# Row maxima of attention scores: transposed by VectorE in 32x32 squares and put in row order through DRAM, instead of by TensorE and ScalarE

## The chip, the cores and the metric

The kernel runs on one core of a Trainium2 chip. A core has TensorE (matrix products, from on-chip memory into the accumulator banks of PSUM), VectorE, ScalarE and GpSimd (elementwise work and reductions; GpSimd does not touch PSUM here), and SyncE, whose queue SP issues the DMA transfers. The engines run side by side and wait for each other by semaphores; each works through its own list in order. The metric is the time on the device in microseconds (us); less is better. The profile names the engines PE (matrix products) and PEld (weight loads of TensorE), DVE (VectorE), ACT (ScalarE), POOL (GpSimd) and SPq (the queue of SyncE).

## The reference

Attention with rotary embedding, a residual sum, a layer norm, a linear layer with weights -1, 0 or 1, and a second residual sum and layer norm; 16 sequences of 512 rows with 128 features, 16 heads of 8.

```
xq, xk, xv = x @ wq.T, x @ wk.T, x @ wv.T            # (16, 512, 16 heads, 8)
xq, xk = apply_rope(xq), apply_rope(xk)
scores = einsum('bqhd,bkhd->bhqk', xq, xk) / sqrt(8)
probs = softmax(scores, axis=-1)
out = einsum('bhqk,bkhd->bqhd', probs, xv) @ wo.T
x = layernorm(x + out)
x = layernorm(x + x @ sign(weight).T)
```

All of it is in fp32. The change concerns the softmax: its row maximum over the keys, which is subtracted before the exponential.

## The kernel before

The work is cut into 64 stages: 16 sequences ("batches" in the code) times four groups of four heads. A stage has eight steps (four tiles of 128 rows times two pairs of heads), a step two matrix products of each kind (`h` is 0 or 1: the two heads of a pair lie in partitions 0 to 63 and 64 to 127). One loop counter, `at`, runs over all steps on every engine, and each engine's list is written by hand against it. The conditions `stage_at(at, slot, step)` and `batch_at(at, slot, step)` say at which `at` an operation of a stage or batch is placed: `stage_at(at, -1, 4)` is step 4 of the stage before. TensorE goes in blocks of four steps.

For each step TensorE computes the scores twice:

- `scores` (L502) puts scores with the queries on the partitions into `r_ps`, a ring of four banks. VectorE takes the negated row maximum of each bank (`score_maxima`, L781), one column of `neg_max` per product, 16 columns per stage. This runs `LEAD` = 16 steps, two stages, ahead of the second kind. The ring is shared with the other products that go to ScalarE: the projections (L528), the values (L533), the output projection (L546) and the last layer (L573). A bank is taken again when what was in it four uses before has been read.
- `shifted_scores` (L493) puts scores with the keys on the partitions into `t_ps`, a ring of three banks, and already has the maximum subtracted: the queries and keys lie in `qk_slot` as rows of bf16 parts, and three more rows (`MAX_ROW`) hold the negated maximum in three bf16 parts against rows of ones. ScalarE takes the exponential of each bank (L683), and `weighted_values` (L518) multiplies the result with the values into `o_ps`.

So the maxima, which VectorE leaves as columns (query on the partition), must come into rows (query along the free axis). Before the change this goes in four moves per stage:

1. GpSimd's `split_maxima` cuts the 16 columns into three bf16 parts, 48 columns (L891 to L897), at step 2 of the stage before the use.
2. TensorE transposes them against a bf16 identity, `ident_b`, into a bank of `t_ps` (`transposed_maxima`, L540), at step 4. For this the t ring has two kinds of use, `"maxima"` and `"shifted"`, listed by `shifted_uses`.
3. ScalarE copies the 48x128 result into `max_t` (L693).
4. SP issues two DMAs (L422) at step 5, which put the three parts of each half's 8 columns into rows 48 to 50 of the half's `qk_slot`. The first `shifted_scores` of the stage wait for them (`mrow_done`).

SP's other DMAs in a stage are four `gather` (L359), and in some stages six `spread` (L349, at step 1), `o_scr` (L411, at step 4) and those of the denominators (L386, L416, L434, L436).

Of the kernel before, what the change touches and what calls it, by code (L numbers as in the profile page):

```python
# [11 lines left out]
P = 128  # L12
HALF = P // 2
TILES = SEQ // P
# [14 lines left out]
MAXIMA = PAIRS * TILES  # L29
# [4 lines left out]
LEAD = 16  # L34
# [56 lines left out]
def maxima_at(at):  # L91
    return stage_at(at, -1, 4)


# [44 lines left out]
def shifted_uses():  # L139

    kinds = []
    for at in range(FIRST, LAST, BLOCK):
        if maxima_at(at) is not None:
            kinds.append("maxima")
        for step in range(at, at + BLOCK):
            if shifted_step(step) is not None:
                kinds += ["shifted", "shifted"]
    return kinds


# [13 lines left out]
def body(nc, x_t, wq_t, wk_t, wv_t, wo_rows, wo_last, den_rows, wf, rope_tab, ident_in, y_out):  # L164
# [6 lines left out]
    rcp_scr = nc.dram_tensor("rcp_scr", (HEADS, SEQ), fp32, kind="Internal").ap()  # L171

    with ExitStack() as ctx:
# [22 lines left out]
        ident_b = sb("ident_b", [P, P], bf16)  # L196
# [19 lines left out]
        neg_max = sb("neg_max", [P, 3, 2, PAIRS, TILES])  # L216
        max_rest = sb("max_rest", [P, 2, MAXIMA])
        max_parts = sb("max_parts", [P, 2, 3, MAXIMA], bf16)
        max_t = sb("max_t", [6 * MAXIMA, 2, P], bf16)
# [40 lines left out]
        gather_done = [sem(f"gather_done{n}") for n in range(SLOTS)]  # L260
        mrow_done = [sem(f"mrow_done{n}") for n in range(2)]
# [12 lines left out]
        maxima_full = sem("maxima_full")  # L274
# [8 lines left out]
        maxima_read = sem("maxima_read")  # L283
# [6 lines left out]
        s_read = sem("s_read")  # L290
        rcp_ready = sem("rcp_ready")
# [26 lines left out]
        SETUP_CONST, SETUP_ALL = 1, 8  # L318
        SIGN_STEPS = 5
        SPREAD = 3 * 16  # L320
        RING_KINDS, T_KINDS = ring_uses(), shifted_uses()
        RING_BEFORE, T_BEFORE = uses_before(RING_KINDS), uses_before(T_KINDS)
# [4 lines left out]

        def t_banks(kind):
            return iter([n % T_BANKS for n, k in enumerate(T_KINDS) if k == kind])
# [10 lines left out]
        def _(sp):  # L340
# [40 lines left out]
            for at in range(FIRST, LAST):  # L381
# [22 lines left out]

                if (m := stage_at(at, 1, 4)) is not None and m % 2 == 1 and m < STAGES - GROUPS:
# [59 lines left out]
        def _(pe):  # L465
# [13 lines left out]
            def t_bank(kind):  # L479
                n = next(t_uses)  # L480
                assert T_KINDS[n] == kind
                if n >= T_BANKS:
                    pe.wait_ge(p_ready if T_KINDS[n - T_BANKS] == "shifted" else maxima_read, T_BEFORE[n - T_BANKS] + 1)
# [518 lines left out]
```

## Time and profile before

| | |
|---|---|
| median of 3 runs | 719.79 us (718.35 to 720.86) |
| the profiled execution, its own time | 718.37 us |
| its span in the profile | 716.6 us |
| TensorE busy | 680.5 us (95%) |
| VectorE busy | 662.5 us (92%) |
| ScalarE busy | 606.5 us (85%) |
| GpSimd busy | 402.2 us (56%) |
| DMA queue q1, share of 16 engines | 40.3% |

The span is the stretch from the first to the last recorded instruction of the profiled execution. Busy time is the sum in which an engine had at least one instruction of its own running. An engine that is nearly always busy need not be what sets the end: for that the profile follows a chain back from the last instruction, at each step to what released it.

### The profile page before, as it was taken

What the parts mean: (1) busy time and instruction counts of PE and PEld (TensorE: products, weight loads), DVE (VectorE), ACT (ScalarE), POOL (GpSimd) and SP (SyncE); (2) the same over time, 40 slices, a digit from 0 to 9 for tenths busy, and PEclk for the clock granted to TensorE, in tenths of its full rate; (3) what the DMA queues carried; (4) which work ended last, traced back from release to release, by engine and by line L of the source; (5) the groups of instructions that cost most, each with busy time, mean ns of one, the idle gap of its engine ahead of it and who ended that gap; (6) DMA issues with size and microseconds to landing.
All of it is one profiled execution on the core that took longest, in us unless ns stands there. A gap on an engine that the chain in (4) does not pass through costs nothing.

```text
span 716.6 us, 14388 instructions
## 1 busy us (share of the span) xinstructions
PE 680.5 (95%) x4552; PEld 197.4 (28%) x4552; DVE 662.5 (92%) x1121; ACT 606.5 (85%) x1219; POOL 402.2 (56%) x688
## 2 busy tenths in 40 slices
PE   4799999999999999999999999999999999999996
PEld 1222222222222222222222222222223222222223
DVE  4599999999999999999999999999999999999935
ACT  1049899999998999998999999999999999989893
POOL 4175447384656747465674847567583856632323
PEclk9579999999999999999999999999999999999999
DMA  4615442535444352543445264444526344432101
GB/s 148 175 48 154 127 130 74 171 95 165 119 145 123 109 170 77 177 125 129 125 125 164 64 177 124 130 134 147 140 64 188 103 151 117 146 95 61 53 13 30
DMA packets 73397, 86.22 MB, mean 120 GB/s; under 512 B 15302, under 2 KB 49094, under 8 KB 73322
## 3 DMA queue, kind: packets, MB, share of 16 engines
q1 hardware_dynamic: 73322, 85.30, 40.3%
q8 instruction: 37, 0.61, 0.4%
q14 instruction: 38, 0.31, 0.2%
HBM read 38.83 MB, written 37.72 MB: 107 GB/s over the span
## 4 chain that ended last, share of the span: by engine, by line
PE 70%; DVE 20%; ACT 5%; issue 3%; DMA 1%; SPq 0%; POOL 0%; POOLq 0%; DVEq 0%; ACTq 0%
PE o_ps L518 27%; DVE neg_max L781 16%; PE r_ps L502 15%; PE t_ps L493 15%; ACT probs L683 5%; PE r_ps L573 4%; PE r_ps L533 2%; PE r_ps L546 2%; DVE sums L806 2%; PE t_ps L540 1%; PE r_ps L528 1%; DVE last_rcp L812 0%; DMA qk_scr<-parts 0%; DMA wq<-wq_t 0%; DMA qk_slot<-qk_scr 0%
## 5 line engine op out<-in xcount | busy, mean ns | idle before, releaser
L781 DVE TENSOR_REDUCE neg_max<-r_ps 128x1 f32<-128x512 f32 x1024 | 620.5, 678 | 26.7 <-PE r_ps L502 22.3
L683 ACT ACTIVATE probs<-t_ps 128x512 f32<-128x512 f32 x1024 | 539.9, 604 | 43.7 <-PE t_ps L493 34.4
L493 PE MATMUL t_ps<-qk_slot 51*128 51x512 bf16 x1024 | 301.6, 383 | 11.5 <-ACT probs L683 9.1
L502 PE MATMUL r_ps<-qk_slot 48*128 48x512 bf16 x1024 | 298.4, 388 | 12.4 <-DMA qk_slot<-qk_scr 8.1
L518 PE MATMUL o_ps<-probs,v_slot 128*32 128x512 f32 x2048 | 272.5, 604 | 0.0
L493 PEld LDWEIGHTS t_ps<-qk_slot 51*128 51x128 bf16 x1024 | 71.3, 93 | 205.7 <-ACT probs L683 193.5
L502 PEld LDWEIGHTS r_ps<-qk_slot 48*128 48x128 bf16 x1024 | 73.2, 94 | 168.0 <-issue 72.7
L872 POOL TENSOR_TENSOR rope_b<-qk_swap,cos_sin 128x512 f32<-128x512 f32 x30 | 38.2, 1274 | 64.4 <-DMA qk_swap<-qk_raw 64.4
L518 PEld LDWEIGHTS o_ps<-probs,v_slot 128*32 128x32 f32 x2048 | 40.4, 108 | 80.6 <-issue 78.7
L891 POOL CAST max_parts<-neg_max 128x16 bf16<-128x16 f32 x64 | 12.7, 198 | 73.8 <-DVE neg_max L781 73.6
L912 POOL TENSOR_SCALAR var<-sums 128x4 f32<-128x4 f32 x15 | 2.9, 193 | 79.0 <-DVE sums L806 79.0
L869 POOL TENSOR_TENSOR rope_a<-qk_raw,cos_sin 128x512 f32<-128x512 f32 x30 | 38.8, 1294 | 2.0 <-ACT qk_raw L701 2.0
L874 POOL TENSOR_TENSOR rope_r<-rope_a,rope_b 128x512 f32<-128x512 f32 x30 | 38.3, 1276 | 0.1
L950 POOL TENSOR_TENSOR sq<-z 128x512 f32<-128x512 f32 x30 | 31.2, 1039 | 9.4 <-ACT z L718 8.9
L943 POOL TENSOR_TENSOR x_mixed<-mixed,x_all 128x512 f32<-128x512 f32 x15 | 19.2, 1280 | 30.7 <-ACT mixed L712 30.7
L879 POOL TENSOR_TENSOR rope_rest<-rope_r,parts 128x512 f32<-128x512 f32 x30 | 34.8, 1159 | 2.4
L883 POOL TENSOR_TENSOR parts<-rope_rest,parts 128x512 bf16<-128x512 f32 x30 | 34.8, 1160 | 0.3
L701 ACT COPY qk_raw<-r_ps 128x512 f32<-128x512 f32 x30 | 17.6, 585 | 19.7 <-PE r_ps L528 19.1
L573 PE MATMUL r_ps<-w_x,x_mixed 128*128 128x256 f32 x120 | 33.9, 405 | 0.0
L806 DVE TENSOR_REDUCE sums<-sq 128x4 f32<-128x512 f32 x30 | 20.3, 675 | 7.4 <-POOL sq L950 7.4
L938 POOL TENSOR_TENSOR att_n<-att 128x512 f32<-128x512 f32 x15 | 19.1, 1272 | 10.7 <-DMA att<-rcp_scr 10.7
L573 PEld LDWEIGHTS r_ps<-w_x,x_mixed 128*128 128x128 f32 x120 | 20.3, 189 | 8.9 <-issue 6.4
(92 smaller groups left out, 399.6 us busy)
## 6 DMA issues: line engine op xcount, KB each, us to landing
qk_slot<-qk_scr SPq DMA_DIRECT2D x256, 96.0 KB, 2.5
qk_scr<-parts SPq DMA_DIRECT2D x32, 384.0 KB, 3.1
qk_scr<-parts SPq DMA_DIRECT2D x32, 256.0 KB, 3.2
qk_swap<-qk_raw SPq DMA_DIRECT2D x30, 256.0 KB, 3.8
o_scr<-o_sum SPq DMA_DIRECT2D x30, 256.0 KB, 2.0
x_all<-x_t SPq DMA_DIRECT2D x16, 256.0 KB, 2.8
qk_scr<-parts SPq DMA_DIRECT2D x32, 128.0 KB, 3.1
att<-o_scr SPq DMA_DIRECT2D x15, 256.0 KB
```

The lines of the kernel that those rows point to most:

```text
L493: pe.matmul(t_ps[:, bank, :], qk_slot[rows, m % SLOTS, 1, u, P * c:P * c + P], qk_slot[rows, m % SLOTS, 0, u, :], start=True, stop=True).t ...
L502: pe.matmul(r_ps[:, ring_bank("score"), :], qk_slot[rows, m % SLOTS, 0, u, P * c:P * c + P], qk_slot[rows, m % SLOTS, 1, u, :], start=True ...
L518: mm = pe.matmul(o_ps[32 * j:32 * j + 32, :], v_slot[:, m % V_SLOTS, c, j, :], probs[:, c, j // 2, j % 2, :], start=(c == 0 and m % 2 == 0 ...
L573: mm = pe.matmul(r_ps[:, bank, 2 * D * i:2 * D * i + 2 * D], x_mixed[:, ts], w_x[:, :, :].rearrange("p a d -> p (a d)"), start=True, stop= ...
L683: act.activation(probs[:, c, u, h, :], t_ps[:, next(shifted_banks), :], ACT.Exp, scale=SCALE).then_inc(p_ready, 1)
L781: dve.tensor_reduce(neg_max[:, m % 3, h, u, c:c + 1], r_ps[:, next(score_banks), :], AX.X, ALU.max, negate=True).then_inc(s_read, 1)
L806: dve.tensor_reduce(sums[:, ts, :].rearrange("p t a -> p (t a)"), sq[:, ts, :, :].rearrange("p t a d -> p (t a) d"), AX.X, ALU.add) \
L869: op = pool.tensor_tensor(rope_a[:, :], qk_raw[:, b % 2, side, :], cos_sin[:, 0, :], ALU.mult)
L872: op = pool.tensor_tensor(rope_b[:, :], qk_swap[:, b % 2, side, :], cos_sin[:, 1, :], ALU.mult)
L874: op = pool.tensor_tensor(rope_r[:, :], rope_a[:, :], rope_b[:, :], ALU.add)
L879: op = pool.tensor_tensor(rope_rest[:, :], rope_r[:, :], parts[:, side, 0, :], ALU.subtract)
L883: op = pool.tensor_tensor(parts[:, side, 2, :], rope_rest[:, :], parts[:, side, 1, :], ALU.subtract)
```

## The change

The route of the maxima is new; what is computed stays the same.

- `neg_max` has 32 columns per buffer (`MAX_COLS`), of which 16 are used, and is set to zero once at the start by VectorE. It has two buffers instead of three.
- VectorE transposes the whole 128x32 buffer in 32x32 squares (`turn_maxima`) into `max_turned`: partition 32 a + i then holds column i of the partitions 32 a to 32 a + 31. It does so behind the first maximum of the next stage.
- GpSimd splits `max_turned`, 32 columns, into the three parts, now in two buffers.
- SP writes the parts to a DRAM buffer, `max_scr`, at step 3, and at step 5 reads them back in row order into the same three rows of `qk_slot`, in pieces of 32 elements.
- TensorE's transpose, ScalarE's copy, `ident_b` and `max_t` are gone. The t ring holds shifted scores alone.

```diff
+MAX_COLS = 32
-def maxima_at(at):
-    return stage_at(at, -1, 4)
+    max_scr = nc.dram_tensor("max_scr", (2, MAX_COLS, P // MAX_COLS, 3, MAX_COLS), bf16, kind="Internal").ap()
...
@@ SP
+                if (m := stage_at(at, -1, 3)) is not None:
+                    sp.wait_ge(msplit, (m + 1) * MSPLIT_STEPS)
+                    if m >= 2:
+                        sp.wait_ge(mrow_done[m % 2], m // 2 * 32)
+                    sp.dma_start(max_scr[m % 2].rearrange("i a k j -> a i (k j)"), max_parts[:, m % 2, :, :].rearrange("p k j -> p (k j)")) \
+                        .then_inc(max_out_done[m % 2], 16)
...
                 if (m := stage_at(at, -1, 5)) is not None:
-                    sp.wait_ge(maxima_read, m + 1)
+                    sp.wait_ge(max_out_done[m % 2], (m // 2 + 1) * 16)
                     for h in range(2):
                         sp.dma_start(
                             qk_slot[HALF * h + MAX_ROW:HALF * h + QK_ROWS, m % SLOTS, 0, :, :]
-                            .rearrange("p u (t c) -> p (u t) c", t=TILES),
-                            max_t[3 * MAXIMA * h:3 * MAXIMA * h + 3 * MAXIMA, m % 2, :],
+                            .rearrange("k u (r j) -> k (u r) j", j=MAX_COLS),
+                            max_scr[m % 2, PAIRS * TILES * h:PAIRS * TILES * (h + 1), :, :, :].rearrange("i a k j -> k (i a) j"),
                         ).then_inc(mrow_done[m % 2], 16)
@@ TensorE
             def shifted_scores(step, h):
                 m, k = stage_of(step)
                 c, u = divmod(k, PAIRS)
-                bank = t_bank("shifted")
+                use = 2 * step + 1 - h
+                if use >= T_BANKS:
+                    pe.wait_ge(p_ready, use - T_BANKS + 1)
...
-            def transposed_maxima(m):
-                bank = t_bank("maxima")
-                pe.wait_ge(msplit, (m + 1) * MSPLIT_STEPS)
-                pe.transpose(t_ps[0:6 * MAXIMA, bank, 0:P // 2].bitcast(bf16),
-                             max_parts[:, :, :, :].rearrange("p h a m -> p (h a m)"), ident_b[:, :]).then_inc(maxima_full, 1)
@@ ScalarE
-                if (m := maxima_at(at)) is not None:
-                    act.wait_ge(maxima_full, m + 1)
-                    if m >= 2:
-                        act.wait_ge(mrow_done[m % 2], (m // 2) * 32)
-                    act.copy(max_t[:, m % 2, :], t_ps[0:6 * MAXIMA, next(maxima_banks), 0:P // 2].bitcast(bf16)) \
-                        .then_inc(maxima_read, 1)
@@ VectorE
-                if k == 0 and m >= 3:
-                    dve.wait_ge(msplit, (m - 2) * MSPLIT_STEPS)
                 for h in range(2):
+                    col = PAIRS * TILES * h + TILES * u + c
                     dve.wait_ge(s_full, 2 * step + h + 1)
-                    dve.tensor_reduce(neg_max[:, m % 3, h, u, c:c + 1], r_ps[:, next(score_banks), :],
+                    dve.tensor_reduce(neg_max[:, m % 2, col:col + 1], r_ps[:, next(score_banks), :],
                                       AX.X, ALU.max, negate=True).then_inc(s_read, 1)
+                    if k == 0 and h == 0 and m:
+                        turn_maxima(m - 1)
+
+            def turn_maxima(m):
+                dve.wait_ge(s_read, (m + 1) * 2 * STEPS)
+                if m >= 2:
+                    dve.wait_ge(msplit, (m - 1) * MSPLIT_STEPS)
+                dve.transpose(max_turned[:, m % 2, :], neg_max[:, m % 2, :]).then_inc(turned, 1)
@@ GpSimd
             def split_maxima(m):
-                maxima = neg_max[:, m % 3, :, :, :].rearrange("p h u t -> p h (u t)")
-                pool.wait_ge(s_read, (m + 1) * 2 * STEPS)
-                if m:
-                    pool.wait_ge(maxima_full, m)
+                part = lambda k: max_parts[:, m % 2, k, :]
+                pool.wait_ge(turned, m + 1)
+                if m >= 2:
+                    pool.wait_ge(max_out_done[m % 2], m // 2 * 16)
...
```

The order of the instructions changes at three places. On TensorE, at step 4 of a stage, between the last products of one block and the first of the next. Before (L502 are the scores, L493 the shifted scores, L533 the values):

```order
L502 MATMUL r_ps<-qk_slot 128x512 [waits s_read] x2
L493 MATMUL t_ps<-qk_slot 128x512 [waits p_ready]
L540 MATMUL t_ps<-ident_b,max_parts 48x128 [waits msplit,p_ready]
L533 MATMUL r_ps<-wv,x_all 128x128 [waits s_read]
L533 MATMUL r_ps<-wv,x_all 128x128 x3
L493 MATMUL t_ps<-qk_slot 128x512 [waits p_ready]
```

The same place of the change (L488 are the scores, L479 the shifted scores, L520 the values):

```order
L488 MATMUL r_ps<-qk_slot 128x512 [waits s_read] x2
L479 MATMUL t_ps<-qk_slot 128x512 [waits p_ready]
L520 MATMUL r_ps<-wv,x_all 128x128 [waits s_read]
L520 MATMUL r_ps<-wv,x_all 128x128 x3
L479 MATMUL t_ps<-qk_slot 128x512 [waits p_ready]
```

L540, with its waits for GpSimd's split and for a free t bank, is gone; nothing else moved.

On VectorE, over one stage and the start of the next, where before there were 16 maxima (L781) in a row:

```order
L781 TENSOR_REDUCE neg_max<-r_ps 128x1 [waits s_full,msplit]
L781 TENSOR_REDUCE neg_max<-r_ps 128x1 [waits s_full] x15
L781 TENSOR_REDUCE neg_max<-r_ps 128x1 [waits s_full,msplit]
```

In the change (L749 are the maxima, L758 the transpose):

```order
L749 TENSOR_REDUCE neg_max<-r_ps 128x1 [waits s_full]
L758 STREAM_TRANSPOSE max_turned<-neg_max 128x32 [waits msplit,s_read]
L749 TENSOR_REDUCE neg_max<-r_ps 128x1 [waits s_full] x16
L758 STREAM_TRANSPOSE max_turned<-neg_max 128x32 [waits msplit,s_read]
```

The transpose came in behind the first maximum of a stage, and the wait for the split moved from that maximum to it.

On SP, in a stage with an `o_scr` DMA, between two groups of gathers. Before:

```order
L359 DMA qk_slot<-qk_scr 48x1024
L411 DMA o_scr<-o_sum 128x512 [waits o_read]
L422 DMA qk_slot<-max_t 3x8x128 [waits maxima_read]
L422 DMA qk_slot<-max_t 3x8x128
L359 DMA qk_slot<-qk_scr 48x1024 [waits spread_q_done,t_full]
```

In the change (L342 are the gathers, L401 `o_scr`, L392 and L412 the new write and read):

```order
L342 DMA qk_slot<-qk_scr 48x1024
L392 DMA max_scr<-max_parts 4x32x96 [waits mrow_done1,msplit]
L401 DMA o_scr<-o_sum 128x512 [waits o_read]
L412 DMA qk_slot<-max_scr 3x32x32 [waits max_out_done1]
L412 DMA qk_slot<-max_scr 3x32x32
L342 DMA qk_slot<-qk_scr 48x1024 [waits spread_q_done,t_full]
```

A write waits for the split ahead of the `o_scr` DMA, and the two DMAs into `qk_slot` wait for that write instead of for ScalarE's copy.

## Rows read from the trace of the kernel before

**Rows 1.** The page: busy times, busy tenths of the DMA engines, chain by engine.

```profile
PE 680.5 (95%) x4552; PEld 197.4 (28%) x4552; DVE 662.5 (92%) x1121; ACT 606.5 (85%) x1219; POOL 402.2 (56%) x688
...
DMA  4615442535444352543445264444526344432101
...
PE 70%; DVE 20%; ACT 5%; issue 3%; DMA 1%; SPq 0%; POOL 0%; POOLq 0%; DVEq 0%; ACTq 0%
```

**Rows 2.** The chain through one batch: start us, us, what.

```profile
301.81 0.39 PE r_ps L502
...
305.49 0.17 PE t_ps L540
...
332.57 0.09 DVE neg_max L781
```

**Rows 3.** VectorE's timeline, that batch and one row before: start, us, what [idle before].

```profile
290.91 1.29 DVE L781 TENSOR_REDUCE neg_max<-r_ps 128x1 f32<-128x512 f32 x2 [0.34 <-POOL max_parts L891]
...
301.67 0.54 DVE L799 RECIPROCAL den_rcp<-den 128x64 f32<-128x64 f32 x1
302.13 4.80 DVE L781 TENSOR_REDUCE neg_max<-r_ps 128x1 f32<-128x512 f32 x8
307.14 9.65 DVE L781 TENSOR_REDUCE neg_max<-r_ps 128x1 f32<-128x512 f32 x16 [0.20 <-PE r_ps L502]
317.07 9.66 DVE L781 TENSOR_REDUCE neg_max<-r_ps 128x1 f32<-128x512 f32 x16 [0.28 <-PE r_ps L502]
...
332.57 1.29 DVE L781 TENSOR_REDUCE neg_max<-r_ps 128x1 f32<-128x512 f32 x2 [0.69 <-PE r_ps L502]
...
343.33 0.54 DVE L799 RECIPROCAL den_rcp<-den 128x64 f32<-128x64 f32 x1
```

**Rows 4.** ScalarE's copy of the maxima: busy us, mean ns | idle before.

```profile
L693 ACT COPY max_t<-t_ps 48x128 bf16<-48x128 bf16 x64 | 16.2, 253 | 0.0
```

**Rows 5.** Timeline of weight loads, an exp and a split in that batch.

```profile
303.40 0.09 PEld L502 LDWEIGHTS r_ps<-qk_slot 48*128 48x128 bf16 x1 [0.16 <-DVE neg_max L781]
...
305.42 0.10 PEld L540 LDWEIGHTS t_ps<-ident_b,max_parts 128*48 128x48 bf16 x1 [0.43 <-ACT probs L683]
...
310.64 2.56 ACT L683 ACTIVATE probs<-t_ps 128x512 f32<-128x512 f32 x5 [0.18 <-PE t_ps L493]
...
312.07 0.20 POOL L891 CAST max_parts<-neg_max 128x16 bf16<-128x16 f32 x1 [0.99 <-DVE neg_max L781]
...
312.91 0.22 POOL L897 TENSOR_TENSOR max_parts<-max_rest,max_parts 128x16 bf16<-128x16 f32 x1
...
320.45 0.09 PEld L493 LDWEIGHTS t_ps<-qk_slot 51*128 51x128 bf16 x1 [0.19 <-ACT probs L683]
```

**Rows 6.** The chain near the start.

```profile
48.67 0.24 PE t_ps L540
```

**Rows 7.** VectorE's timeline near the end: its smallest operations.

```profile
710.49 0.17 DVE L826 TENSOR_SCALAR last_var<-last_sums 128x2 f32<-128x2 f32 x1
710.57 0.16 DVE L828 TENSOR_SCALAR last_var<-last_sums 128x2 f32<-128x2 f32 x1
...
712.89 0.48 DVE L836 TENSOR_SCALAR y<-last_z,last_rstd 128x128 f32<-128x128 f32 x2
```

**Rows 8.** SP's timeline in that batch: start, us of issuing, what.

```profile
316.72 1.49 SPq L422 DMA_DIRECT2D qk_slot<-max_t  x2
...
329.89 4.08 SPq L349 DMA_DIRECT2D qk_scr<-parts  x6
...
337.09 1.48 SPq L422 DMA_DIRECT2D qk_slot<-max_t  x2
```

**Rows 9.** DMA issues: KB each, median us to landing.

```profile
qk_scr<-parts SPq DMA_DIRECT2D x32, 384.0 KB, 3.1
...
rcp_scr<-den_rcp SPq DMA_DIRECT2D x15, 32.0 KB, 2.1
```

**Rows 10.** The gathers into qk_slot (L359), least, median and greatest.

```profile
DMA to landing us min/median/max: 2.1/2.5/4.1
```

More of the change, by code:

```diff
@@ L136, in ring_uses @@
     return kinds
[L139 to L148, printed above, removed]
 def rope_table():
@@ L215, in body @@
         v_slot = sb("v_slot", [P, V_SLOTS, TILES, GH, 32])
[L216 to L219, printed above, removed]
+        neg_max = sb("neg_max", [P, 2, MAX_COLS])
+        max_turned = sb("max_turned", [P, 2, MAX_COLS])
+        max_rest = sb("max_rest", [P, MAX_COLS])
+        max_parts = sb("max_parts", [P, 2, 3, MAX_COLS], bf16)
         probs = sb("probs", [P, TILES, PAIRS, 2, SEQ])
@@ L260, in body @@
         gather_done = [sem(f"gather_done{n}") for n in range(SLOTS)]
+        max_out_done = [sem(f"max_out_done{n}") for n in range(2)]
         mrow_done = [sem(f"mrow_done{n}") for n in range(2)]
@@ L290, in body @@
         s_read = sem("s_read")
+        turned = sem("turned")
+        rows_clear = sem("rows_clear")
         rcp_ready = sem("rcp_ready")
@@ L317, in body @@
         FIRST_STEPS, ROPE_STEPS, MSPLIT_STEPS, NORM_STEPS = 7, 7, 4, 5
-        SETUP_CONST, SETUP_ALL = 1, 8
+        SETUP_CONST, SETUP_ALL = 1, 7
         SIGN_STEPS = 5
         SPREAD = 3 * 16
-        RING_KINDS, T_KINDS = ring_uses(), shifted_uses()
-        RING_BEFORE, T_BEFORE = uses_before(RING_KINDS), uses_before(T_KINDS)
+        RING_KINDS = ring_uses()
+        RING_BEFORE = uses_before(RING_KINDS)
         def ring_banks(kind):
             return iter([n % RING for n, k in enumerate(RING_KINDS) if k == kind])
-        def t_banks(kind):
-            return iter([n % T_BANKS for n, k in enumerate(T_KINDS) if k == kind])
         def rope_count(b, side, steps):
@@ L466, in _ @@
             uses = iter(range(len(RING_KINDS)))
-            t_uses = iter(range(len(T_KINDS)))
             read = {"score": s_read, "qk": qk_read, "value": v_read, "mixed": mixed_read, "dens": last_rcp_ready,
@@ L477, in ring_bank @@
                 return n % RING
[L479 to L483, printed above, removed]
-                return n % T_BANKS
             def shifted_scores(step, h):
@@ L492, in shifted_scores @@
                 rows = slice(HALF * h, HALF * h + QK_ROWS)
-                pe.matmul(t_ps[:, bank, :], qk_slot[rows, m % SLOTS, 1, u, P * c:P * c + P],
+                pe.matmul(t_ps[:, use % T_BANKS, :], qk_slot[rows, m % SLOTS, 1, u, P * c:P * c + P],
                           qk_slot[rows, m % SLOTS, 0, u, :], start=True, stop=True).then_inc(t_full, 1)
@@ L598, in _ @@
             for at in range(FIRST, LAST, BLOCK):
-                if (n := maxima_at(at)) is not None:
-                    if n == 0:
-                        pe.wait_ge(setup_g, SETUP_ALL)
-                        pe.wait_ge(rows_set, 2 * 16)
-                    transposed_maxima(n)
                 if (b := query_at(at)) is not None:
@@ L674, in _ @@
                 ring_banks("qk"), ring_banks("value"), ring_banks("mixed"), ring_banks("out")
-            maxima_banks, shifted_banks = t_banks("maxima"), t_banks("shifted")
             def exp(step, h):
@@ L682, in exp @@
                     act.wait_ge(pv_done, (m - 1) * TILES + c + 1)
-                act.activation(probs[:, c, u, h, :], t_ps[:, next(shifted_banks), :], ACT.Exp, scale=SCALE).then_inc(p_ready, 1)
+                act.activation(probs[:, c, u, h, :], t_ps[:, (2 * step + 1 - h) % T_BANKS, :], ACT.Exp, scale=SCALE).then_inc(p_ready, 1)
             act.wait_ge(first_v_full, 1)
@@ L791, in _ @@
                     score_maxima(step)
+                if at == STAGES * STEPS - LEAD:
+                    turn_maxima(STAGES - 1)
                 if first_dens_at(at):
```

21 lines of the change are left out of this document (10 added, 11 removed).

## The prediction

> **What bounds the kernel now.** I read the busy times first: TensorE 95%, VectorE 92%, ScalarE 85%, GpSimd 56% of the span [rows 1]. Shares so close together name no bound, so the chain that ended last comes next: 70% of it is TensorE, 20% VectorE, 5% ScalarE [rows 1]. Followed through one batch (four stages of eight steps), it has two stretches: from 301.81 it stays on TensorE, but for two hops to an exp and back, and from 332.57 on VectorE [rows 2], until just after the reciprocal of 343.33 [rows 3]. Then it returns to TensorE. A batch is 41.3 us long: VectorE's reciprocal for the denominators starts at 301.67 and again at 343.33 [rows 3], which is 41.66, and this batch has one wait of 0.69 where the one before has 0.34 [rows 3], 0.35 less. (That 0.34 is put down to GpSimd's split; it read the buffer two stages earlier, so I take it for the same wait for TensorE.)
>
> VectorE is nearly as full. Its 64 score maxima of a batch follow each other every 0.598 us (307.14 to 317.07 less the wait of 0.28, for 16, with about 0.08 of overlap lost at the wait), though each lasts 0.68 (two that follow each other take 1.29) [rows 3]. VectorE idles only in the TensorE stretch: 0.20, 0.28, once more 0.28 in the next stage, and 0.34 us [rows 3]. At each of them the overlap of 0.08 is lost as well, so VectorE has 1.10 + 0.32 = 1.42 us to give per batch, and no more.
>
> **What is removed.** The transpose of the maxima by TensorE (L540) stands on the chain at 305.49 with 0.17 us [rows 2], and so in three stages of the four. The fourth of the batch lies under VectorE's stretch, where it costs nothing. The freed time is real: after L540 come other matmuls (L533, L546, L573, by stage), which wait for a bank whose read VectorE ends well before. At the first of them that bank holds the fifth maximum of the run from 302.13, and 302.13 + 4 x 0.6 + 0.68 = 305.2, while L540 begins at 305.42 [rows 3, 5]. So the matmul behind it can move forward by the whole 0.17: -0.51 us per batch. At the two ends L540 is on the chain with 0.24 us [rows 6], three times in all: -0.7 us.
>
> The ScalarE copy of 0.253 us goes too [rows 4]. I cost it at nothing, because ScalarE stands before TensorE, not behind it, at the hops: it had waited for L493 just before the exp [rows 5]. Were it on the path in the three stages, -0.76 more per batch. The same holds for the t banks: the exps whose banks the shifted scores wait for are the same ones with L540 gone, as L540 waited for the third exp back itself.
>
> **What is added on VectorE.** One transpose of 128x32 fp32 per stage, behind the first maximum of the next stage. Its wait for the maxima is already met there, since one reduction lies between. The trace has none, so I bound it by what VectorE's small operations take of its stream. Two of 128x2 start 0.08 us apart; two of 128x128 take 0.48 together, duration about 0.28, so 0.20 apart [rows 7]. Between them 32 elements give 0.08 + 0.12 x 30/126 = 0.11. A transpose must gather its square before it can write; I take t = 0.12. Lower end 0.08; upper end 0.54, the reciprocal of 128x64 [rows 3].
>
> Here a rule speaks against the change. The timeline shows reductions of 0.68 that start 0.60 apart [rows 3]. The Trainium skill ("VectorE: DVE Perf Modes", section "The DRAIN you can't avoid") says that the next operation does not start until the pipe is empty. By that rule nothing overlaps; the trace disagrees for reductions, and no row here shows it for a transpose.
>
> Of the four transposes one falls in VectorE's stretch (at 333.2, behind the first maximum from 332.57): +t. The other three fall in the TensorE stretch and use up idle time: 1.42 of it, less the 0.51 by which TensorE comes sooner, leaves 0.91 for 3t = 0.36. One place is tighter. At 303.40 TensorE loads weights the moment that VectorE has read the second bank, and the load takes 0.09 [rows 5]. The matmul ahead of it keeps TensorE until about 0.2 after that, so about 0.09 is spare, and a transpose ahead of that read passes on t - 0.09 = 0.03 there.
>
> Per batch: -0.51 + 0.12 + 0.03 = -0.36 us. For 15 batches -5.4, with the ends -6.1.
>
> **What is added on SP and GpSimd.** GpSimd starts its four steps later by a maximum and the transpose (0.7 us), on 32 columns instead of 16, a few hundredths each. It had waited 0.99 us there and is 56% busy [rows 1, 5]. Then SP writes the parts to DRAM, waits, and reads them back in two DMAs of 96 pieces of 64 bytes. Stage by stage, with its neighbours on SP:
> - The stage with an o_scr DMA. The split runs from 312.07 to 313.13 [rows 5]; new end 312.07 + 0.7 + 1.1 = 313.9. The write lands 2.1 us later, as rcp_scr<-den_rcp does [rows 8, 9], at 316.0. The read can be issued then; before, the rows were issued at 316.72, since SP waited for ScalarE's copy [rows 8]. So the new route is 0.7 ahead of the old one. With 0.75 for the second issue and 2.1 to 2.5 to land [rows 8, 10] the rows are in at 319.3. TensorE wants them at 320.45 [rows 5].
> - The stage with six spread DMAs, 329.89 to 333.97, which the write now stands behind: issued at 334.0, landing by 336.1, or 337.1 if it takes the spread's 3.1. Before: 337.09 [rows 8, 9]. No later.
> The DMA engines are 2 to 6 tenths busy [rows 1], so 192 small pieces per stage find room. What would end the cover is a read that needs over 3.7 us to land (320.45 - 316.0 - 0.75) instead of 2.5; the slowest gather took 4.1 [rows 10]. Behind the waiting L493 then stand the scores, and behind these VectorE.
>
> **The rivals.**
> 1. *The transpose does not overlap.* By the rule above it costs its duration and the overlap that the reduction ahead loses: 0.16 to 0.17 for 128x2 [rows 7], 0.20 for 32 columns, plus 0.08: t = 0.28. Per batch -0.51 + 0.28 + 0.19 = -0.04: -0.6, with the ends -1.3. No change. For it: a wholly different data path; against it: all neighbours overlap. 0.13.
> 2. *The rows come late*, the other sign. The read of 64-byte pieces takes 4.1 to land [rows 10] in every o_scr stage (30 of them): 0.4 us late each, +12 us and the -6: 726. At 3.9 the +6 eats the gain; it decides from there on. For it: two more DRAM trips in series, SP in order. Against: the lead of 0.7 worked out above. 0.11. A t above 0.4 would be slower too: VectorE would bind everywhere at 4t - 1.42 per batch, t = 0.54 giving +0.74 and +11 us. 0.05.
> 3. *ScalarE and the t banks were on the path.* Then TensorE comes sooner by the copy as well, until VectorE has no idle left: -1.42 + 4 x 0.12 = -0.94 per batch, -14 and the ends, -15 us: 705. ScalarE waits for TensorE at the hops, which speaks against it. 0.08.
> 4. *The forecast*: 0.63.
>
> **How the numbers follow.** The profiled execution took 718.37 us, 1.8 beyond its span of 716.6; with -6.1 it would be 712.3. The median of the three runs shown is 719.79, so the predicted median is 713.7. The forecast alone spans t = 0.08 to 0.20: -8 to -3, 712 to 717. A measurement here tells about 0.3% (2.2 us) from no change. Faster: forecast and rival 3, 0.71. Same: rival 1, 0.13. Slower: rival 2 and the long transpose, 0.16. The range takes in part of rivals 3 and 2: 706 to 722.
>
> **What would show it.** Right: the transpose lasts about 0.2 us and the stream of maxima grows by 0.1 to 0.15 at it; the waits of 0.28 for L502 in mid-stage shrink to nothing or near, that of 0.34 at the start of the fourth stays; a batch is 40.9 to 41.0; no L493 waits for a DMA; ScalarE's busy time falls by 16 us. Wrong: maxima starting 0.28 or more late behind each transpose; L493 waiting for qk_slot from max_scr; a batch under 40.6, which would mean that the ScalarE copy or the t banks counted.

## The result, and the profile after

The changed kernel takes 715.18 us (median of 6 runs, 714.21 to 715.96) against 719.77 us (718.35 to 720.86, 6 runs) for the one before: a ratio of 0.9935, 95% interval 0.9924 to 0.9946, so 4.6 us less. The execution profiled took 715.29 us with a span of 713.5 us; before it was 718.37 and 716.6, so 3.1 us less.

The page after, for [rows 1]: busy times, the DMA engines' busy tenths and the DMA totals, the chain by engine.

```profile
PE 673.7 (94%) x4488; PEld 190.6 (27%) x4488; DVE 670.1 (94%) x1186; ACT 598.6 (84%) x1155; POOL 407.0 (57%) x687
...
DMA  4615451635445363554445264455526354432200
...
PE 61%; DVE 27%; issue 3%; ACT 3%; DMA 3%; SPq 1%; POOL 1%; POOLq 0%; DVEq 0%; ACTq 0%
```

TensorE lost 6.8 us of work, and VectorE gained 7.6 and is now as full as TensorE. ScalarE lost 7.9 us, not the 16 that the prediction took from [rows 4]: the 64 copies lasted 16.2 us, but in the trace before only 6.9 us of that lay beside no other instruction of ScalarE, and the engine's busy time counts what overlaps once. The share of VectorE on the chain rose from 20 to 27%, that of TensorE fell from 70 to 61%. DMA is on it with 3% in place of 1%; the place is shown below.

VectorE's timeline over one batch, for [rows 3] (L749 are the maxima, L758 the transposes, L779 the reciprocal):

```profile
301.63 0.54 DVE L779 RECIPROCAL den_rcp<-den 128x64 f32<-128x64 f32 x1
302.09 0.63 DVE L749 TENSOR_REDUCE neg_max<-r_ps 128x1 f32<-128x512 f32 x1
302.63 0.20 DVE L758 STREAM_TRANSPOSE max_turned<-neg_max 128x32 f32<-128x32 f32 x1
302.75 9.71 DVE L749 TENSOR_REDUCE neg_max<-r_ps 128x1 f32<-128x512 f32 x16
312.38 0.20 DVE L758 STREAM_TRANSPOSE max_turned<-neg_max 128x32 f32<-128x32 f32 x1
312.51 9.77 DVE L749 TENSOR_REDUCE neg_max<-r_ps 128x1 f32<-128x512 f32 x16
...
331.75 0.69 DVE L749 TENSOR_REDUCE neg_max<-r_ps 128x1 f32<-128x512 f32 x1 [0.29 <-PE r_ps L488]
332.35 0.20 DVE L758 STREAM_TRANSPOSE max_turned<-neg_max 128x32 f32<-128x32 f32 x1
...
342.60 0.54 DVE L779 RECIPROCAL den_rcp<-den 128x64 f32<-128x64 f32 x1
```

From reciprocal to reciprocal it is 40.97 us. Over the whole kernel a batch is taken as the sum of the medians of its four stages, each measured from its first maximum to that of the next stage (stages 8 to 59). That is 40.97 too, against 41.30 before: -0.335 per batch. The first stage of a batch here is the one behind the reciprocal, the fourth that of VectorE's stretch. The waits of 0.20 and 0.28 in mid-stage no longer show, but the timeline lists only waits above 0.15 us: the ninth maximum of a stage still starts 0.02, 0.14 and 0.11 us late in the first three stages (0.28, 0.36 and 0.36 before), counted against the usual 0.598 from start to start. The one of 0.34 at the head of the fourth stage is there with 0.29, now put down to TensorE, as the prediction had read it. A transpose lasts 0.20, and the maximum behind it starts 0.12 to 0.13 after it.

The chain of the same batch, for [rows 2]: start, us, what.

```profile
304.91 0.32 PE t_ps L479
...
305.44 0.00 PE t_ps L479
305.45 1.09 PE r_ps L520 x8
...
332.35 0.20 DVE max_turned L758
```

The 0.17 of the transpose on TensorE is gone between the shifted scores and the values (L520). The new transpose is on the chain once, in VectorE's stretch.

SP's timeline and the loads of the first shifted scores of two stages, for [rows 8] and [rows 5]. The first fence is SP's (start, us of issuing, what), the second that of the weight loads of L479:

```profile
302.64 1.19 SPq L384 DMA_DIRECT2D qk_swap<-qk_raw  x2
304.06 0.58 SPq L392 DMA_DIRECT2D max_scr<-max_parts  x1
...
307.27 0.63 SPq L412 DMA_DIRECT2D qk_slot<-max_scr  x2
...
313.81 0.56 SPq L392 DMA_DIRECT2D max_scr<-max_parts  x1
...
316.03 0.69 SPq L412 DMA_DIRECT2D qk_slot<-max_scr  x2
...
333.78 0.52 SPq L392 DMA_DIRECT2D max_scr<-max_parts  x1
...
336.14 0.71 SPq L412 DMA_DIRECT2D qk_slot<-max_scr  x2
```

```profile
310.52 0.09 PEld L479 LDWEIGHTS t_ps<-qk_slot 51*128 51x128 bf16 x1 [0.30 <-ACT probs L658]
...
320.20 0.09 PEld L479 LDWEIGHTS t_ps<-qk_slot 51*128 51x128 bf16 x1 [0.21 <-ACT probs L658]
```

In the stage with the `o_scr` DMA the write leaves at 313.81 (313.9 was expected) and the read at 316.03 (316.0 expected), 4.2 us ahead of the load at 320.20; before, the rows left 3.7 ahead of theirs (316.72 and 320.45, [rows 5, 8]). Behind the spread the read leaves at 336.14 in place of 337.09 [rows 8]. In stages 8 to 56 it leaves 4.9 to 5.9 us ahead of its use there, against 5.3 to 5.7. In these two stages the route through DRAM leaves about as much time as the old one did. The loads wait for an exp, not for a DMA. One stage the prediction did not name: where `qk_swap` is issued just ahead, 3.2 us pass from the write to the read, and the read leaves at 307.27 for a use at 310.5, 3.3 us ahead; before it was 4.0 (306.55 and 310.51 in the same views). Once in the steady part, in such a stage, that was too little. The read left at 471.62 and TensorE waited:

```profile
474.80 0.37 PE L479 MATMUL t_ps<-qk_slot 51*128 51x512 bf16 x1 [0.20 <-DMA qk_slot<-max_scr]
```

At the start it went wrong by more. The chain from 47 to 67 us, third stage (start, us, what):

```profile
47.60 0.13 DVE max_turned L758
...
51.45 1.17 POOL parts L862
...
52.64 0.39 SPq L332
...
56.01 3.15 DMA qk_scr<-parts
...
61.27 3.33 DMA max_scr<-max_parts
...
64.92 1.97 DMA qk_slot<-max_scr
...
67.02 0.37 PE t_ps L479
```

The second batch's rotary work on GpSimd stands behind the split, which now waits for a transpose. Its spread leaves at 52.64 (51.22 before), but 1.20 of these 1.42 us are a later first maximum, which is no part of the change (below); 0.22 are left for the transposes. The larger part is the way through DRAM: counted from the first maximum, the rows left SyncE after 37.3 us before (60.41), and now the write leaves behind spread and swaps after 36.9 (61.27) and the read only 3.3 us later (64.61). TensorE waits 1.11 us for the rows at 67.02. The list of waits has these two in the whole kernel, 1.3 us together.

### The profile page after: what moved, and what is told of

Same layout as the page of the kernel before. It is cut to its first block, busy times and chain, and to the rows that moved or that the text cites. A ratio compares the mean times of both kernels' runs of the same rounds, so it can differ in the third digit from the quotient of the medians.

```text
span 713.5 us, 14264 instructions
## 1 busy us (share of the span) xinstructions
PE 673.7 (94%) x4488; PEld 190.6 (27%) x4488; DVE 670.1 (94%) x1186; ACT 598.6 (84%) x1155; POOL 407.0 (57%) x687
## 4 chain that ended last, share of the span: by engine, by line
PE 61%; DVE 27%; issue 3%; ACT 3%; DMA 3%; SPq 1%; POOL 1%; POOLq 0%; DVEq 0%; ACTq 0%
PE o_ps L505 23%; DVE neg_max L749 22%; PE r_ps L488 15%; PE t_ps L479 12%; PE r_ps L554 4%; ACT probs L658 3%; DVE sums L786 2%; PE r_ps L520 2%; PE r_ps L527 2%; DMA max_scr<-max_parts 1%; DMA qk_scr<-parts 1%; DMA qk_slot<-max_scr 1%; SPq L332 1%; DVE max_turned L758 1%; DVE last_rcp L792 0%
## 5 line engine op out<-in xcount | busy, mean ns | idle before, releaser
L749 DVE TENSOR_REDUCE neg_max<-r_ps 128x1 f32<-128x512 f32 x1024 | 624.2, 679 | 16.7 <-PE r_ps L488 15.6
L488 PE MATMUL r_ps<-qk_slot 48*128 48x512 bf16 x1024 | 302.9, 389 | 15.5 <-DMA qk_slot<-qk_scr 9.5
L479 PE MATMUL t_ps<-qk_slot 51*128 51x512 bf16 x1024 | 304.4, 383 | 10.2 <-ACT probs L658 7.4
L479 PEld LDWEIGHTS t_ps<-qk_slot 51*128 51x128 bf16 x1024 | 71.0, 94 | 203.2 <-ACT probs L658 191.7
L488 PEld LDWEIGHTS r_ps<-qk_slot 48*128 48x128 bf16 x1024 | 72.6, 94 | 186.1 <-DVE neg_max L749 87.0
L870 POOL CAST max_parts<-max_turned 128x32 bf16<-128x32 f32 x64 | 13.4, 209 | 112.2 <-DVE max_turned L758 112.2
```

The costliest lines, as they stand in the source:

```text
L479: pe.matmul(t_ps[:, use % T_BANKS, :], qk_slot[rows, m % SLOTS, 1, u, P * c:P * c + P], qk_slot[rows, m % SLOTS, 0, u, :], start=True, sto ...
L488: pe.matmul(r_ps[:, ring_bank("score"), :], qk_slot[rows, m % SLOTS, 0, u, P * c:P * c + P], qk_slot[rows, m % SLOTS, 1, u, :], start=True ...
L749: dve.tensor_reduce(neg_max[:, m % 2, col:col + 1], r_ps[:, next(score_banks), :], AX.X, ALU.max, negate=True).then_inc(s_read, 1)
```

## The experiments

All intervals are at 95%. Line numbers shift by a few between kernels: in most of those below the scores are L490 instead of L488, and the shifted scores L481 instead of L479. "Batch" is the sum of medians defined above, 41.30 before and 40.97 after.

**Taking TensorE's transpose out of the kernel before.** `b_no_pe` keeps ScalarE's copy, from a constant tile. The wait of GpSimd's split for the transpose goes too:

```diff
-                if (n := maxima_at(at)) is not None:
-                    transposed_maxima(n)
...
-                    act.wait_ge(maxima_full, m + 1)
+                    act.wait_ge(msplit, (m + 1) * MSPLIT_STEPS)
...
-                    act.copy(max_t[:, m % 2, :], t_ps[0:6 * MAXIMA, next(maxima_banks), 0:P // 2].bitcast(bf16)) \
+                    act.copy(max_t[:, m % 2, :], ident_b[0:6 * MAXIMA, :]) \
```

> The kernel before without TensorE's transpose of the maxima and without its use of a t bank; ScalarE still makes a copy of the same shape at the same place, from a constant, so the shifted scores get a constant in place of the maxima. Theory of the prediction: the transpose is on the chain with 0.17 us in three stages of four, so a batch falls from 41.30 to 40.79 us, and the whole by about 8 us with the ends (ratio 0.989). Rival (ScalarE's copy or the t banks hold TensorE, and the transpose alone is hidden behind them): batch within 0.2 of 41.30, less than 3 us in all.

`b_no_pe_act` leaves that copy out as well and fills the tile once at the start:

```diff
-                    act.copy(max_t[:, m % 2, :], ident_b[0:6 * MAXIMA, :]) \
...
-                    sp.wait_ge(maxima_read, m + 1)
+                    sp.wait_ge(msplit, (m + 1) * MSPLIT_STEPS)
```

> The same without ScalarE's copy as well; the shifted scores get a constant in place of the maxima. Theory: the copy costs nothing, so batch and time equal those of the run that keeps it (batch 40.79, within 0.05). Rival: the copy is on the path in three stages, 0.25 us each, and the batch falls by up to 0.75 more, until VectorE has no idle left (39.9).

Measured: `b_no_pe` 714.94 us, ratio 0.9917 [0.9895, 0.9939], batch 40.87 (-0.434). `b_no_pe_act` 713.3 us, 0.9903 [0.9886, 0.992], batch 40.82 (another -0.049). VectorE's timeline of `b_no_pe`:

```profile
302.20 0.54 DVE L797 RECIPROCAL den_rcp<-den 128x64 f32<-128x64 f32 x1
302.66 24.27 DVE L779 TENSOR_REDUCE neg_max<-r_ps 128x1 f32<-128x512 f32 x40
327.09 4.87 DVE L779 TENSOR_REDUCE neg_max<-r_ps 128x1 f32<-128x512 f32 x8 [0.17 <-PE r_ps L500]
332.65 1.29 DVE L779 TENSOR_REDUCE neg_max<-r_ps 128x1 f32<-128x512 f32 x2 [0.69 <-PE r_ps L500]
```

Forty maxima now follow each other with no wait that the timeline lists, where before there were waits of 0.20 and 0.28 [rows 3]. VectorE isn't full, though: 39 x 0.598 + 0.68 is 24.00 us, and the row says 24.27. In the trace the ninth maximum of a stage still starts 0.11, 0.21 and 0.24 us late in the first three stages. By stage, first to fourth, the gain is 0.166, 0.150, 0.119 and 0: nothing in the stage of VectorE's stretch, as predicted. With the copy out as well the third stage gains 0.167 too, and no other stage changes. So the copy on ScalarE is worth 0.05 per batch, all of it in that one stage, 0.7 us in all; the 0.76 per batch of the rival is excluded. Both together give -0.484 of the -0.51 predicted, and 0.02 is missing in the second stage, unexplained.

In all the two runs took 4.7 and 6.3 us less than the kernel before, where 8 were expected of both. Their profiled executions reach the first maximum 1.5 to 1.6 us later than before, as the change's does by 1.2 (see the start, below). In that of `b_no_pe` TensorE's granted clock also stayed at its lower level until 53.4 us, where in the other twelve traces it rose at 46.3 to 49.0, and the third stage of the kernel took 11.32 us instead of 10.12 (stretch, busy time of TensorE, granted clock, DMA share and GB/s):

```profile
50.00:53.00 3.00, 3.00 (x8) 0.50 0.01 2
```

So of the 2.3 us between the two profiled executions 1.6 lie in the first eight stages, and most of it isn't the copy. Whether the unprofiled executions had the same start isn't known.

**Adding the transpose on VectorE alone.** `b_turn` is the kernel before with an idle transpose at the place of the new one:

```diff
                                       AX.X, ALU.max, negate=True).then_inc(s_read, 1)
+                    if k == 0 and h == 0 and m:
+                        dve.wait_ge(s_read, m * 2 * STEPS)
+                        dve.transpose(idle_out[:, m % 2, :], idle_in[:, :]).then_inc(turned, 1)
```

> The kernel before with a 128x32 transpose by VectorE added behind the first maximum of each stage, from an idle tile, read by nobody. Theory: 0.125 us of VectorE's stream each, of which one in four falls in VectorE's stretch and one passes on about 0.03: batch 41.30 + 0.15 = 41.45, +2.5 us in all. Rival (VectorE binds all through): 4 x 0.125 = +0.5 per batch, +8 us.

Measured: 721.44 us, ratio 1.002 [1.0006, 1.0034], batch 41.40 (+0.097). Its VectorE:

```profile
314.60 0.20 DVE L789 STREAM_TRANSPOSE idle_out<-idle_in 128x32 f32<-128x32 f32 x1
314.73 4.23 DVE L785 TENSOR_REDUCE neg_max<-r_ps 128x1 f32<-128x512 f32 x7
319.14 5.47 DVE L785 TENSOR_REDUCE neg_max<-r_ps 128x1 f32<-128x512 f32 x9 [0.18 <-PE r_ps L506]
```

All of the +0.097 lies in the stage of VectorE's stretch (11.219 to 11.313 us); the other three stages are within 0.002 of before. In these three the wait in mid-stage shrinks (0.28 to 0.18 in the row above) and takes the transpose in. The price is 0.09 net and not 0.125: the maximum behind the transpose starts 0.125 later, but the one after that follows in 0.566 us instead of 0.598. The "tight place", priced at 0.03, costs nothing here. The removal and the transpose together make -0.434 + 0.097 = -0.337 against -0.335 measured, but that agreement is luck: it leaves the copy out, with which it would be -0.386. The other way round, the changed kernel's batch is 0.148 longer than that of `b_no_pe_act`, which has neither TensorE's transpose nor the copy nor a transpose on VectorE: once TensorE comes sooner, the four transposes cost 0.15 and not 0.10.

**What the copy is worth in the changed kernel.** `a_act` puts an idle copy of 48x128 back on ScalarE at its old place:

```diff
+                if (m := stage_at(at, -1, 4)) is not None:
+                    act.wait_ge(msplit, (m + 1) * MSPLIT_STEPS)
+                    act.copy(idle_out[:, m % 2, :], idle_in[:, :]).then_inc(idle_done, 1)
```

> The changed kernel with a copy by ScalarE of the size and at the place of the one that the change took out (48x128 bf16, once per stage), of idle data. Theory: ScalarE has room, batch 40.97 to 41.02. Rival: the copy is on the path, batch 41.2 or more.

```profile
L672 ACT COPY idle_out<-idle_in 48x128 bf16<-48x128 bf16 x64 | 18.7, 292 | 0.0
```

Measured: 715.52 us, 0.9937 [0.9923, 0.9951], batch 40.99 (+0.02). With 18.7 us of work added on ScalarE, the batch grows by 0.02. So the copy that was worth 0.05 is worth 0.02 once VectorE carries its transposes.

**A second transpose, and another place.** `a_turn2` issues the transpose twice. `a_turn_early` issues it once, directly behind the last maximum of its own stage, with a bare wait for it:

```diff
                 dve.transpose(max_turned[:, m % 2, :], neg_max[:, m % 2, :]).then_inc(turned, 1)
+                dve.transpose(idle_out[:, m % 2, :], neg_max[:, m % 2, :]).then_inc(idle_done, 1)
```

```diff
-                    if k == 0 and h == 0 and m:
-                        turn_maxima(m - 1)
...
                     score_maxima(step)
+                    if step % STEPS == STEPS - 1:
+                        turn_maxima(step // STEPS)
```

> The changed kernel with a second transpose behind each. The batch of the changed kernel is 40.97. In it VectorE has only one wait left, 0.29 + 0.08 us, before the fourth stage. Theory of the prediction (idle not yet used up): one transpose in VectorE's stretch and one that is passed on at the tight place, +0.25 per batch: 41.22, +4 us. Rival (VectorE has become the bound over the three stages that had closed their waits): 4 x 0.125 less the 0.37 that is left = +0.13 to +0.5 per batch, the waits before the fourth stage gone.

> The changed kernel with each transpose directly behind the last maximum of its own stage, on whose completion it waits, everywhere. Theory: the wait for that maximum costs VectorE its overlap of 0.08 and the time of the semaphore, so each transpose takes 0.2 to 0.3 of its stream instead of 0.125; VectorE binds in three stages of the four, so a batch is 0.3 to 0.6 longer (41.3 to 41.6), less what is won at the start. Rival (VectorE has slack): batch 40.97 to 41.05.

Measured: `a_turn2` 720.16 us, 1.0005 [0.9993, 1.0017], batch 41.28 (+0.309 on the change); `a_turn_early` 718.37 us, 0.9982 [0.9971, 0.9993], batch 41.20 (+0.238). VectorE in the two, first `a_turn2`:

```profile
315.19 0.20 DVE L760 STREAM_TRANSPOSE max_turned<-neg_max 128x32 f32<-128x32 f32 x1
315.31 0.17 DVE L761 STREAM_TRANSPOSE idle_out<-neg_max 128x32 f32<-128x32 f32 x1
315.40 9.71 DVE L751 TENSOR_REDUCE neg_max<-r_ps 128x1 f32<-128x512 f32 x16
```

```profile
301.79 9.69 DVE L749 TENSOR_REDUCE neg_max<-r_ps 128x1 f32<-128x512 f32 x16
311.51 0.21 DVE L756 STREAM_TRANSPOSE max_turned<-neg_max 128x32 f32<-128x32 f32 x1
311.64 9.71 DVE L749 TENSOR_REDUCE neg_max<-r_ps 128x1 f32<-128x512 f32 x16
```

A second transpose takes 0.09 of the stream (315.31 to 315.40), and four of them, 0.36, cost 0.31: 0.09, 0.04, 0.09 and 0.09 by stage, near the upper of the two expectations (0.25, or 0.13 to 0.5). In the kernel before the first one cost its price in one stage of four; here the next one does in three. But VectorE doesn't bind throughout: the wait at the head of the fourth stage, which that rival expected gone, is still there with 0.31. VectorE's idle time per batch, 1.42 before, is about 0.7 in the change and 0.6 in `a_turn2`; what is left of it covers little. Which instruction hands the delay on in each stage isn't shown. In `a_turn_early` the transpose starts 0.03 after the last maximum has ended (301.79 + 9.69 = 311.48), where behind an unrelated maximum it starts 0.08 before that one's end (302.09 + 0.63 = 302.72, start 302.63). With 0.01 more behind it that is 0.13 lost four times a batch, 0.5. The wait at the head of the fourth stage takes in 0.23 of it (0.29 to 0.06), the small ones in mid-stage some more, and +0.24 is left, a little under the 0.3 to 0.6 expected. That the transpose stands behind the first maximum of the next stage is worth 3.7 us, 714.7 (`a_again`, beside it on the chip) against 718.37.

**How late the rows may come.** `a_wait7` and `a_wait6` hold the read of the rows back until TensorE has done seven or six of the eight steps of the stage before (the diff is that of `a_wait7`, the other has 6 for its 7):

```diff
                     sp.wait_ge(max_out_done[m % 2], (m // 2 + 1) * 16)
+                    if m:
+                        sp.wait_ge(t_full, 2 * ((m - 1) * STEPS + 7))
```

> The changed kernel, in which the read of the rows of a stage also waits until TensorE has finished the shifted scores of seven of the eight steps of the stage before. In the changed kernel's trace the rows are in 0.4 to 1.0 us before TensorE wants them in the stage with the spread DMAs and 1.5 to 4.2 us before in the others. Theory: with the read 1.3 us ahead of the use and 1.7 to 2.3 us needed, the rows come 0.4 to 1.1 us late in every stage, TensorE, and VectorE behind it, waits for them, and the time grows by 20 to 50 us. Rival (the cover is large, as the prediction had it: the banks and the exps still queued hide it): under 5 us more.

> The same with six of the eight steps: the read is 2.6 us ahead of the use. Theory: in time by 0.3 to 0.9 us in three stages of four, just in time or up to 0.1 late in the stage with the spread DMAs (latency 2.0 to 2.7 there): 0 to 2 us more than the changed kernel.

Measured: `a_wait7` 735.35 us, 1.0214 [1.019, 1.0238], batch 41.72, 20 us more than the change and at the lower edge of what was expected; `a_wait6` 722.32 us, 1.0033 [1.0014, 1.0052], batch 41.20. The chain of `a_wait6`:

```profile
311.33 0.26 SPq L414
...
311.64 2.04 DMA qk_slot<-max_scr
...
313.81 0.37 PE t_ps L481
```

And the waits for it in `a_wait6` and `a_wait7` (us in all, times, longest):

```profile
PE t_ps L481 <- DMA qk_slot<-max_scr: 13.6, 24, 2.4
```

```profile
PE t_ps L481 <- DMA qk_slot<-max_scr: 29.0, 31, 2.9
```

From the issue of the read to the matmul that waits for it it takes 2.5 us here, 2.1 to 2.9 in 50 of the 55 such places of the two kernels, and up to 3.6 in the rest. So six steps left no spare. `a_wait6` took 7 us more than the change, where 0 to 2 were expected: in its profile stages 8 to 59 take 5.9 more and the first eight 2.8. Part of both is the clock, which fell to its lower level behind waits of 2.44 and 1.69 us (at 67.4 and 357.6 us; the last section has the price, about 1.5 us each). In the change the lead is 5.5 us in the stages without any of these DMAs, 4.9 to 5.9 behind the spread, 3.3 (2.6 at the least) behind the swaps and 4.3 with `o_scr` alone. The rival of late rows is real as a mechanism. With the usual 2.5 us it would have needed the read to leave 0.8 us later in the stage with the swaps, and 1.8 us or more in the others; at 471.62 the read needed 3.2 us, and there the spare was used up.

**The start.** `a_again` is the changed kernel once more. `a_hold` makes GpSimd's first product of the second batch wait for VectorE's last cast of the first. `a_start` adds to it that the transposes of the first two stages stand behind the last maximum of their own stage:

```diff
                     pool.wait_ge(qk_read, (b - 1) * 2 + side + 1)
+                    if b == 1 and side == 0:
+                        pool.wait_ge(first_rope, 4 * FIRST_STEPS - 2)
```

```diff
-                    if k == 0 and h == 0 and m:
+                    if k == 0 and h == 0 and m > 2:
                         turn_maxima(m - 1)
...
                     score_maxima(step)
+                    if step in (STEPS - 1, 2 * STEPS - 1):
+                        turn_maxima(step // STEPS)
```

> The changed kernel as it is, once more, beside the three below on the same chip. Theory: batch 40.97 as in its first trace; the first maximum begins at 24.3 or at 23.2, whichever way the casts of VectorE and the first rotary product of GpSimd fall at 14.7 us. If that is chance from run to run, this trace may differ from the first by 1.1 us at the start and nowhere else.

> The changed kernel, in which GpSimd's first rotary product (rope_a of batch 1) waits until VectorE is past its last cast of batch 0, so that the two can't run at once. Theory: the cast that took about 1 us beside it takes 0.3 again, the first maximum begins at 23.2 instead of 24.3, and the time falls by 1.1 us; nothing else changes, as that product's result is not wanted before 34 us. Rival (the cast was slow for another reason): first maximum at 24.3 still.

> The same hold, and the transposes of the first two stages directly behind the last maximum of their own stage, where VectorE has 1.3 and 0.9 us to wait anyway. Theory: GpSimd's splits of stages 0 and 1 start 1.2 and 0.8 us or more sooner, the rotary chain of batch 1 and its DMAs with them, and the rows of stage 3 (the third write, at 61.3) are in time: stages 0 to 7 take 82.0 instead of 82.66, in all 1.1 + 0.7 less than the changed kernel, 713.4. Rival (GpSimd's wait was not what made those rows late): as the run with the hold alone.

Measured: `a_again` 714.7 us, 0.9933 [0.9913, 0.9953]; `a_hold` 713.78, 0.9919 [0.9903, 0.9936]; `a_start` 713.55, 0.9918 [0.9902, 0.9934], the fastest of the three and faster than both kernels. The intervals overlap, so the traces have to tell them apart. The cast and the product beside it, in the change and then in `a_again`:

```profile
14.74 1.55 DVE L738 CAST parts<-first_rest 128x256 bf16<-128x256 f32 x2
...
14.84 1.30 POOL L848 TENSOR_TENSOR rope_a<-qk_raw,cos_sin 128x512 f32<-128x512 f32 x1 [1.38 <-ACT qk_raw L670]
```

```profile
12.70 2.96 POOL L837 TENSOR_TENSOR wf_sign<-wf_pos,wf_neg 128x128 f32<-128x128 f32 x1
...
14.17 0.50 DVE L738 CAST parts<-first_rest 128x256 bf16<-128x256 f32 x2
```

The first maximum starts at 24.33 in the change, 22.63 in `a_again`, 23.13 before. In `a_hold`, whose two casts take 0.49, it starts at 22.73, but so it does in `a_again` without the hold; in both GpSimd was already held up at 12.7 to 12.9, so the hold's own effect isn't shown. Between first maximum and the ninth stage `a_start` takes 81.91 us against 82.66 in `a_hold`: -0.75, for 0.7 expected. Its third write leaves at 59.08 instead of 59.88, and no wait of L479 for a DMA is left.

## Why the prediction was right

**The gain of TensorE's transpose** was predicted as -0.51 per batch. Taken out alone it gave -0.434, in the three stages named and not in the fourth. This is the term that was most mis-sized. 0.05 of the missing 0.08 came with ScalarE's copy, in the third stage, so the 0.17 wasn't free of the copy there as the prediction had it. The banks that "VectorE ends well before" are no longer free in good time once the transpose is gone: in `b_no_pe` the weight loads of the projections, the values, the output projection and the last layer wait 12.5 + 6.0 + 5.5 + 6.0 = 30 us for VectorE's maxima, where before only the projections' waited, 5.8 us. That didn't cost the gain in the first and the third stage, which reach the whole 0.17, and whether it is behind the missing 0.02 of the second isn't shown.

**ScalarE's copy and the t banks** were costed at nothing. The copy was worth 0.05 beside -0.434, and 0.02 in the change. The rival with 0.76 per batch is excluded by two runs.

**The transpose on VectorE** was costed at 0.12 of the stream, and 0.12 to 0.13 is in the timeline, 0.09 net of the maximum behind. It was to cost its price once per batch and be swallowed three times, and `b_turn` shows just that with 0.097. The further 0.03 for a tight place was not found there. In the changed kernel the four cost 0.148 over `b_no_pe_act`, 0.095 of it in the fourth stage. That is the 0.12 + 0.03 of the prediction in size, by luck, since neither part is what was reckoned. The rule of the Trainium skill ("VectorE: DVE Perf Modes", section "The DRAIN you can't avoid"), by which the next operation waits for the pipe to empty, would have made it 0.28: the trace disagrees where the operations don't wait for each other (0.20 long, next one 0.12 behind its start). The same section says that a next operation that is not held starts earlier, which the prediction left out, and the trace agrees with that. Where the transpose did wait for the operation ahead, in `a_turn_early`, it started only after that one's end, and the change shrank from 4.6 us to 0.9 against its own run of before.

**The sum per batch** was -0.36, measured -0.335. By the parts taken out or added alone it would be -0.434 - 0.049 + 0.097 = -0.386, so the parts don't simply add up. The lower price of the copy in the changed kernel (0.02 instead of 0.05) is 0.03 of the difference; 0.02 stays unexplained.

**The ends** were to give -0.7. In the profiled executions the change has +1.20 before the first maximum, +0.38 in the first eight stages, -4.57 in stages 8 to 60 and -0.09 in what is left: -3.1 in all. The +1.20 is no part of the change, since the same kernel profiled again starts at 22.63, ahead of the old one. The +0.38 is: the third stage's rows come 1.11 late, because the write stands behind spread and swaps and takes its 3.3 us only then. Starting the first two splits sooner, as `a_start` does, is enough to undo it. The price of 0.7 for the ends was itself about right: without TensorE's transpose and the copy (`b_no_pe_act`) the first eight stages take 0.66 less and the end 0.30 less. What was put at nothing was the new route at the start. The prediction had looked at a stage with an `o_scr` DMA and at one with a spread, but not at the start, where spread, swaps and write stand in one queue. That the medians differ by 4.6 and not 3.1 fits the chance of that start, but the runs without a profile can't be split up in this way.

**The route through DRAM** was to leave 0.7 ahead of the old one in the `o_scr` stage (0.69 measured) and no later behind the spread (0.95 earlier, of which 0.8 is the stage itself, which begins that much sooner). The stage with the swaps was not looked at, and there it leaves 0.7 later. With 3.3 us against a usual need of 2.1 to 2.9 it held but for one stage of the steady part (0.20 us), with less to spare than the prediction had allowed for anywhere. So of its signs of being right, "no L493 waits for a DMA" failed twice, by 1.3 us together, and "ScalarE's busy time falls by 16 us" failed too.

## What to carry to other kernels

When two engines are within a few per cent of each other, price what an edit takes from the one in the stages where that one binds, and what it adds to the other only in the stages where the other binds; here that gave -0.36 per batch, and it held to 0.03, in part by luck. Such an edit spends idle time that hid it, and the next one of the same kind cost most of its price (0.31 of 0.36). Count idle time from start to start, since a timeline that leaves out short waits makes an engine look full. Take out together what is removed together: TensorE's transpose alone gave less than with the copy. Put a small operation that needs the last result behind one unrelated operation, and look at the prologue apart from the steady state: its queues hold together what later stages keep apart.

## What the runs showed of the hardware

**VectorE and GpSimd hold each other up.** Two casts of 128x256 that take 0.48 to 0.50 us took 1.55 when a GpSimd product of 1.30 started 0.10 after the first of them. In the thirteen traces of this case, five (the change, `b_no_pe`, `b_no_pe_act`, `b_turn`, `a_wait7`) have this slow pair at 14.7 to 15.2 us, and their first maximum starts at 24.2 to 24.7; the other eight start at 22.6 to 23.2. In five of these eight the same two meet a little later and it is the product that is held up, 2.00 us instead of 1.27, while the casts keep their 0.48. In the other three a GpSimd product of 0.45 took 2.96 at 12.7 to 12.9, beside a row of VectorE's operations that read two SBUF operands or cast. The Trainium skill ("SBUF — State Buffer", section "SBUF: two separate sides") tells of a port pair that the two engines share and of which the first to start keeps the other out for the whole instruction. The trace agrees with a lock rather than with shared bandwidth: the casts end at 16.29, just after the product's end at 16.14.

**The clock fell after a late read.** Time, busy time of TensorE, granted clock, DMA share and GB/s by stretch, in `a_act` and then in `a_again`:

```profile
67.00:69.00 2.00, 2.00 (x12) 0.53 0.19 55
...
70.00:72.00 2.00, 2.00 (x14) 0.86 0.03 6
```

```profile
67.00:69.00 2.00, 2.00 (x18) 1.00 0.01 5
```

TensorE had waited 1.39 us for the rows in `a_act`, 1.25 in `a_again`. In the first the clock went to its lower level, 1.2 GHz, soon after the matmuls had begun again, and the fifth stage took 11.21 us instead of 9.66; in the second it stayed at 2.4 GHz. The same fall stands behind the waits of 1.60 in `a_turn2`, 2.44 in `a_wait6` and 2.92 in `a_wait7` at that place, and not behind those of 0.68 in `a_turn_early`, 1.11 in the change and 1.13 in `a_hold`. Where the fall came, the fifth stage was 1.4 to 1.7 us longer. The length of the wait alone doesn't decide it: `a_wait7` waits 2.01 us at 278.7 and 1.71 at 615.3, and the granted clock stays at its upper level there, while in `a_wait6` it fell behind a wait of 1.69 at 356.1.

**The issue of a DMA** with 96 pieces of 64 bytes takes SP 0.31 us (0.63 for two at 307.27), where the two with 24 pieces of 256 bytes took 1.49 [rows 8]: the number of pieces did not set it.
